# Casts and picks of the message stage in halves of eight columns, with another order of TensorE's work

**Trace summary.** How to read it: one execution, slowest core, us unless ns; L and a number is a source line. 1 busy time by engine, 2 the same in 40 slices (tenths; PEclk the granted TensorE clock), 3 DMA queues, 4 the chain that set the end, 5 groups by cost and what they waited for, 6 DMA issues and landing times. The chain is left out here.

```text
span 3301.2 us, 70238 instructions
## 1 busy us (share of the span) xinstructions
PE 2868.4 (87%) x20200; PEld 2402.7 (73%) x20201; DVE 2425.0 (73%) x5978; ACT 1634.8 (50%) x3211; POOL 743.3 (23%) x733
## 2 busy tenths in 40 slices
PE   4676768888888886999999999987999999599998
PEld 2333357787777776888888888765777777499998
DVE  8788877777776775888888888766666666666665
ACT  3664246666666664222222222475777777633332
POOL 1000025555555553000000000021122122122222
PEclk8897789999999998999999999998999999799999
DMA  2332047777777777999989989300344444566664
GB/s 45 113 115 73 1 136 296 293 289 297 292 293 280 292 290 284 334 328 333 334 320 334 331 328 335 101 0 20 123 163 160 163 177 158 201 201 212 210 214 144
DMA packets 214807, 710.53 MB, mean 215 GB/s; under 512 B 28495, under 2 KB 104313, under 8 KB 189514
## 3 DMA queue, kind: packets, MB, share of 16 engines
q1 hardware_dynamic: 130778, 405.55, 36.2%
q0 software_dynamic: 83952, 304.02, 23.7%
HBM read 383.91 MB, written 340.05 MB: 219 GB/s over the span
## 5 line engine op out<-in xcount | busy, mean ns | idle before, releaser
L1409 PE MATMUL coll_ps_sum<-coll_rows,coll_hot 128*128 128x256 f32 x2940 | 658.5, 381 | 26.4 <-DVE coll_hot L1344 26.2
L1060 PE MATMUL send_ps_msg<-send_parts,send_pick 128*128 128x256 f32 x3584 | 560.2, 301 | 106.6 <-ACT send_msg L1100 98.8
L1409 PEld LDWEIGHTS coll_ps_sum<-coll_rows,coll_hot 128*128 128x128 f32 x2940 | 549.9, 190 | 105.8 <-DVE coll_hot L1344 30.5
L1060 PEld LDWEIGHTS send_ps_msg<-send_parts,send_pick 128*128 128x128 f32 x3584 | 477.6, 199 | 127.5 <-DVE send_pick L963 69.7
L1100 ACT ACTIVATE send_msg<-send_ps_msg 128x1024 f32<-128x1024 f32 x448 | 455.5, 1027 | 228.8 <-PE send_ps_msg L1060 192.9
L915 POOL DMA_INDIRECT messages<-send_msg,send_to x448 | 475.8, 1062 | 365.4 <-ACT send_msg L1100 223.7
L963 DVE TENSOR_SCALAR send_pick<-send_ps_local,edges_down 128x512 fp32r<-128x512 f32 x448 | 334.6, 747 | 199.6 <-PE send_ps_local L1048 164.5
L1344 DVE TENSOR_SCALAR coll_hot<-coll_nodes,coll_rows 128x128 f32<-128x128 f32 x1470 | 394.2, 347 | 2.5 <-DMA coll_rows<-messages 1.1
L1463 ACT ACTIVATE nodes_hid<-coll_ps_turned 128x256 f32 (+1 forms) x98 | 37.6, 383 | 551.5 <-PE coll_ps_turned L1241 551.5
L2005 DVE TENSOR_TENSOR gate_act_lo<-gate_act_h,gate_act_hi 128x512 fp32r<-128x512 f32 x200 | 142.1, 711 | 166.5 <-ACT gate_act_hi L1914 148.3
L2462 PE MATMUL exp_ps_y<-exp_w_hi,exp_hT_hi 128*128 x840 | 244.2, 291 | 7.2 <-DVE exp_hT_lo L2416 7.2
(11 more groups left out here) (324 smaller groups left out, 5795.5 us busy)
## 6 DMA issues: line engine op xcount, KB each, us to landing
coll_rows<-messages SPq DMA_DIRECT2D x98, 1300.0 KB, 7.6
coll_rows<-messages SPq DMA_DIRECT2D x98, 1170.0 KB, 7.6
exp_pay<-regions SPq DMA_DIRECT2D x105, 646.0 KB
send_window<-node_rows SPq DMA_DIRECT2D x112, 128.0 KB
node_rows<-sort_xn SPq DMA_DIRECT2D x25, 512.0 KB, 5.0
coll_own<-node_rows SPq DMA_DIRECT2D x98, 128.0 KB, 4.2
sort_xt<-in_x_dram SPq DMA_DIRECT2D x24, 512.0 KB, 4.3
layers_w<-in_x_dram SPq DMA_DIRECT2D x24, 384.0 KB
```

Source lines behind the costliest of these rows:

```text
L1060: ins = pe.matmul(ps_msg[:, q % 2, a, :], pick[:, q * RUN + a, :], parts[:, s % 2, part, :], start=(part == 0), stop=(part == 1))
L1409: ins = pe.matmul(ps_sum[:, s, 0:D], hot_of(s, j), features(u, j), start=(j == CX), stop=(j == CJ - 1))
```

**Old kernel.**

- median of the timed runs: 3291.89 us (3286.88 to 3292.93)
- profiled execution, its own time: 3303.05 us
- span of the profile: 3301.2 us
- sending stage, first to last start of `keep` (L1100): 465.3 to 1285.0 us
- 970 to 1050 us, inside that stage: PE, DVE, ACT, POOL busy: 69.32, 58.34, 52.03, 47.34 us of 80
- the same stretch: granted TensorE clock, DMA share: 0.96, 0.78

**Task.**

```python
msgs = edge_vals[:, None] * x[edge_col]        # x is the layer-normed input, 12500 x 256
agg = jax.ops.segment_sum(msgs, edge_row, num_segments=n)
h = (1.0 + eps[0]) * x + agg
h = _bn_relu(h @ W1 + b1, g1, be1)
h = _bn_relu(h @ W2 + b2, g2, be2)
...
x = x + layer(_layernorm(x))
x = x + ffn(_layernorm(x))                     # top-1 of eight experts
```

**Modification.** Casts and picks take halves of 8 columns: `ps_local` becomes one buffer of 8 columns in place of two of 4, and a group has two casts of 8 matmuls and two picks of 128x1024 in place of four casts of 4 matmuls and four picks of 128x512. Gathers and the copies by ScalarE stay in quarters. TensorE's order within a group becomes gather, gather, cast, sort, gather, gather, cast, turn. A cast now waits for the pick of the half before it, since there is one buffer. VectorE makes the second half of group i at the start of its group i, and the first half of group i + 1 after the rows of group i + 3. ScalarE takes the sorted numbers after its second copy, not after its first, and the turned ones after its fourth.

```diff
--- before.py
+++ after.py
@@ -838,7 +838,7 @@
         zeros = m.sb("zeros", [P, ROW])
         ps_found = m.ps("ps_found", [P, 512])
         ps_turned = m.ps("ps_turned", [P, 512])
-        ps_local = m.ps("ps_local", [P, 2, RUN, P])
+        ps_local = m.ps("ps_local", [P, QJ // 2, P])
         ps_msg = m.ps("ps_msg", [P, 2, RUN, D])
 
         in_row_ready = m.sem("in_row_ready")
@@ -954,13 +954,13 @@
                         k.vals[:, ds(i, 1), :, :, :].rearrange("p o t v u -> p (o t) v u").unsqueeze(3).to_broadcast(wide),
                         ALU.mult).then_inc(of_slot_ready, 1)
 
-                def picks(i, q):
+                def picks(i, h):
 
                     if later(i, 1):
-                        dve.wait_ge(gathered, QS * (i - 1) + q + 1)
-                    dve.wait_ge(cast_done, QS * i + q + 1)
+                        dve.wait_ge(gathered, QS * (i - 1) + 2 * h + 2)
+                    dve.wait_ge(cast_done, 2 * i + h + 1)
                     dve.sem_inc(dve_turn, 1)
-                    dve.tensor_scalar(pick[:, q * RUN:(q + 1) * RUN, :], ps_local[:, q % 2], k.down[:, 0:1], None,
+                    dve.tensor_scalar(pick[:, h * QJ // 2:(h + 1) * QJ // 2, :], ps_local[:], k.down[:, 0:1], None,
                                       ALU.is_equal).then_inc(pick_ready, 1)
 
                 def meta(i, s, d, turn):
@@ -986,21 +986,17 @@
                 def group(i, s, turn):
                     steps.restart()
                     near, far = (s + 1) % SLOTS, (s + 2) % SLOTS
+                    picks(i, 1)
                     if comes(i, 1):
                         rest(i + 1, near)
-                        picks(i + 1, 0)
                     if comes(i, 3):
                         rows_of(i + 3, (s + 3) % 2)
                     if comes(i, 1):
-                        picks(i + 1, 1)
+                        picks(i + 1, 0)
                     if comes(i, 3):
                         slots_of(i + 3, (s + 3) % 2)
-                    if comes(i, 1):
-                        picks(i + 1, 2)
                     if comes(i, 2):
                         meta(i + 2, far, far % 2, turn if s + 2 < SLOTS else turn + 1)
-                    if comes(i, 1):
-                        picks(i + 1, 3)
 
                 for i in range(2):
                     rows_of(i, i)
@@ -1008,11 +1004,8 @@
                 meta(0, 0, 0, 0)
                 rest(0, 0)
                 picks(0, 0)
-                picks(0, 1)
                 rows_of(2, 0)
-                picks(0, 2)
                 slots_of(2, 0)
-                picks(0, 3)
                 meta(1, 1, 1, 0)
                 all_groups(dve, group)
 
@@ -1038,21 +1031,21 @@
                         pe.wait_ge(localT_ready, i)
                     pe.matmul(ps_turned[0:QJ, 0:P], local[:, d, :], k.ident16[:], start=True, stop=True).then_inc(turned, 1)
 
-                def cast(i, d, q):
-
-                    if q == 0:
+                def cast(i, d, h):
+
+                    if h == 0:
                         pe.wait_ge(localT_ready, i + 1)
-                    if q >= 2 or later(i, 1):
-                        pe.wait_ge(pick_ready, QS * i + q - 1)
-                    for a in range(RUN):
-                        ins = pe.matmul(ps_local[:, q % 2, a, :], k.spread[:, q * RUN + a, :], localT[:, d, :], start=True, stop=True)
+                    if h == 1 or later(i, 1):
+                        pe.wait_ge(pick_ready, 2 * i + h)
+                    for j in range(QJ // 2):
+                        ins = pe.matmul(ps_local[:, j, :], k.spread[:, h * QJ // 2 + j, :], localT[:, d, :], start=True, stop=True)
                     ins.then_inc(cast_done, 1)
 
                 def gather(i, s, q):
 
                     if q == 0:
                         pe.wait_ge(rest_ready, i + 1)
-                    pe.wait_ge(pick_ready, QS * i + q + 1)
+                    pe.wait_ge(pick_ready, 2 * i + q // 2 + 1)
                     if q >= 2 or later(i, 1):
                         pe.wait_ge(kept, QS * i + q - 1)
                     for a in range(RUN):
@@ -1063,30 +1056,24 @@
 
                 def group(i, s, turn):
                     gather(i, s, 0)
+                    gather(i, s, 1)
                     if comes(i, 1):
                         cast(i + 1, (s + 1) % 2, 0)
                     if comes(i, 2):
                         sort(i + 2, s % 2)
-                    gather(i, s, 1)
+                    gather(i, s, 2)
+                    gather(i, s, 3)
                     if comes(i, 1):
                         cast(i + 1, (s + 1) % 2, 1)
-                    gather(i, s, 2)
-                    if comes(i, 1):
-                        cast(i + 1, (s + 1) % 2, 2)
                     if comes(i, 2):
                         turn_local(i + 2, s % 2)
-                    gather(i, s, 3)
-                    if comes(i, 1):
-                        cast(i + 1, (s + 1) % 2, 3)
 
                 sort(0, 0)
                 turn_local(0, 0)
                 sort(1, 1)
                 cast(0, 0, 0)
+                turn_local(1, 1)
                 cast(0, 0, 1)
-                turn_local(1, 1)
-                cast(0, 0, 2)
-                cast(0, 0, 3)
                 all_groups(pe, group)
 
             @block.scalar
@@ -1111,7 +1098,7 @@
                 def take_turned(i, d):
                     act.wait_ge(turned, i + 1)
                     if later(i, 2):
-                        act.wait_ge(cast_done, QS * (i - 1))
+                        act.wait_ge(cast_done, 2 * (i - 1))
                     act.activation(localT[0:QJ, d, :], ps_turned[0:QJ, 0:P], ACT.Copy).then_inc(localT_ready, 1)
 
                 def high(i, s, turn):
@@ -1126,13 +1113,13 @@
                     if comes(i, 1):
                         high(i + 1, (s + 1) % SLOTS, turn if s + 1 < SLOTS else turn + 1)
                     keep(i, s, turn, 0)
+                    keep(i, s, turn, 1)
                     if comes(i, 2):
                         take(i + 2, s % 2)
-                    keep(i, s, turn, 1)
                     keep(i, s, turn, 2)
+                    keep(i, s, turn, 3)
                     if comes(i, 2):
                         take_turned(i + 2, s % 2)
-                    keep(i, s, turn, 3)
 
                 take(0, 0)
                 act.wait_ge(localT_clear, 1)
```

**Forecast.** The prediction took TensorE, the fullest engine, to set the pace of the sending stage (about 820 us, 112 groups). Saving 0.15 us a group over 112 groups gave 17 us less, 3275 us, between 3237 and 3318 us.

**Outcome.** Run time went up by 1.0%.

| | before | after |
|---|---|---|
| median of all timed runs | 3293.79 us (3286.88 to 3296.06) | 3326.21 us (3305.9 to 3341.59) |
| profiled execution, its own time | 3303.05 us | 3325.76 us |
| span of the profile | 3301.2 us | 3324.0 us |
| sending stage, first to last turn of local rows | 822.0 us | 850.4 us |
| period of a group: 10% under, median, mean, 10% over | 5.89, 7.01, 7.38, 9.44 us | 6.24, 7.67, 7.62, 9.18 us |

The kernel became slower: ratio 1.0101, 95% interval 1.0079 to 1.0123, about 32 us. The sending stage alone grew by 28.4 us between the two profiles. A period is the time from one record of the turn of local rows on TensorE (`send_ps_turned`, one a group) to the next; the first and last four are left out. The median moved to 7.67 us, and half of the groups (51%) took between 7.55 and 7.8 us; before, none did.

The account below looks back on a forecast made before the run.

Parts of the forecast that it names:

- The work saved: Sending stage, TensorE's path: fewer gather/cast switches and no wait for a pick two quarters back; 0.15 us a group, 17 us.
- The merged pick: VectorE in the sending stage: two picks merged into one take 1.2 to 1.3 us, saving some 0.2 us a group off the path.
- the slack: Picks under TensorE's gathers: second has about 1 us to spare, first about 1.5 us; neither should bind without a stall.
- VectorE running late: Sending stage: VectorE 1.59 us late, read as an engine's delay passed on where slack is short.
- VectorE's wait of 122.9 us: Waits before picks in 500 us of the sending stage, 1.8 us a group, taken to show VectorE is not full.
- The strongest way to the other side: Sending stage: 1.5 us stalls absorbed less well, TensorE's standing grows 0.25 us a group, 28 us, to 3320 us; slower 0.33.

**Why the prediction was wrong.**

The prediction was 3275 us, between 3237 and 3318 us; measured were 3326.21 us, 1.0% slower and outside the range.

- **The work saved was sized right.** I had counted 0.15 us less a group from fewer switches between gather and cast. With the indirect DMAs taken out of the stage, the quarters took 5.79 us a group and the halves 5.66 us, 0.13 us less, and 12.2 us from first to last group. The merged pick was put at 1.2 to 1.3 us and took 1.28 us; the 0.66 us that this was worked out from is the distance from a pick to another instruction of VectorE, not to the next pick as I read it.

- **The step that failed is the slack.** With a single buffer a cast needs the pick just before it. I laid the new order out with the durations of records and concluded that a pick has 1 to 1.5 us to spare under two gathers, so that no wait would bind without a stall. Instead TensorE waited 70.3 us of the stage at casts for picks, 1.2 us before. A pick starts when TensorE's signal of its cast arrives, not when the cast's record ends, and in this stage the signal is often late. Pairing each semaphore update in the trace with the last record before it of a matmul that raises it, the signal of a cast came on average 0.72 us after the start of that record in the kernel before and 1.11 us in the kernel after (one in ten over 2.6 us), that of a gather 0.87 and 1.21 us; in the stage without indirect DMAs they take 0.23 and 0.29 us. In the kernel after 41% of the casts' signals came over 1 us later than those 0.23 us (19% before), so the spare time was often gone before the pick began.

- **What holds the signals is GpSimd's issuing of indirect DMAs**, as far as runs can show it. Of the casts' signals in the kernel after that fell due while GpSimd ran no indirect DMA and had ended none in the last 0.7 us, 5% came over 0.3 us late; in the 0.7 us behind one, 28%; while one ran, 69% (its first half) and 83% (its second). The data that these DMAs move does not tell these apart: when the signals of the first kind fell due, 14.6 of the 16 DMA engines on average were at a packet of it, and 13.8 when those fell due while one was issued. Taking the indirect DMAs out brought the halves from 7.55 us a group on average to 5.66 us with hardly any wait of TensorE; putting them back with one row a run in place of four brought 7.52 us.

- **I read the sign of it as something else.** Before the prediction the timeline showed a pick at 803.22 us after VectorE had idled for 1.59 us, and I called it VectorE running late. The cast that it waited for had been recorded long before, with GpSimd issuing in between, in the same timeline of the kernel before:

```profile
800.71 0.40 PE L1048 MATMUL send_ps_local<-send_localT,edges_spread 128*128 128x128 f16 x4
...
801.56 0.96 POOL L915 DMA_INDIRECT messages<-send_msg,send_to  x1 [0.56 <-issue]
```

  The cast was over at 801.11 us by its record, 2.1 us before the pick; a cast's signal stands in the trace at 803.08 us, 0.14 us before it. VectorE was on time; the signal was not. VectorE's wait of 122.9 us in 500 us before picks was read as room, where 100.6 us of it ended with a cast's signal.

- **The main cause of the outcome** is that TensorE's signals come up to 2 or 3 us late while GpSimd issues indirect DMAs, and that the kernel after, with its shorter lead of casts over picks and its pairs of gathers, bears this less well. Without indirect DMAs the same halves in the same order waited 1.3 us at casts for picks and were faster than the quarters; with them TensorE waited 70.3 us there. Giving the casts of the kernel before a lead of one pick in place of two, and nothing else, made it 21 us slower (3318.1 us, 116.2 us of waits for picks at casts). Putting its gathers in pairs, with ScalarE's small copies moved to match, made it 24 us slower (3320.76 us). Halves with the single buffer and the gathers apart took 3315.81 us, and the new order of all engines with quarters 3334.44 us. VectorE's new order was not run by itself; that last kernel has it beside the pairs and took 14 us more than the pairs alone. The prices don't add up: together they cost 32 us. In the runs waits move more than they add: with the shorter lead alone, the 98.8 us that gathers had waited for ScalarE were gone. From the first to the last group of the profiles TensorE stood still 43.7 us longer (168.9 for 125.2 us) and was busy 15.3 us less, which makes the 28.4 us by which the stage grew.

- **The strongest way to the other side was named, with its size but not its cause.** The prediction gave 3320 us if single buffering and pairs of gathers absorbed stalls of VectorE or ScalarE less well, and gave a slower kernel a chance of one third. That the lost buffer and the pairs would cost was right; but the stalls were neither engine's own, and a signal of a cast or gather over 0.3 us late is no rare event: while an indirect DMA was issued, most of the casts' signals were.

- **Left open**: by what path the issuing of indirect DMAs holds TensorE's signals, and why half of the groups settle at 7.67 us. I had a ring in mind, a run of four indirect DMAs that holds the next group's first gather, whose copy starts the next run, with pairs of gathers as what makes such runs. But halves with the gathers apart had 77% of their groups at 7.55 to 7.8 us and 76% of the indirect DMAs in runs of four. And a wait of GpSimd for that gather before a group's third indirect DMA left 94% of them in runs of four and took 3384.58 us, with 299 us of waits for that gather, so the ring was never broken. Why pairs of gathers cost is shown by the runs only as a price, not as a mechanism.

**What to carry to other kernels.**

Measure the distance from a producer's record to its consumer's start wherever the consumer was idle, and lay out a new order with that distance, not with the durations of records; an idle time "released by" an engine whose record ended long ago is a late signal, not slack. Where signals are late, a second buffer is worth more than fewer, larger instructions: here the merge saved 12 us of work, and the lead given up cost about 20 us. Before tuning the order around such a stage, take the suspected disturber out in a copy of the stage in the same launch: here it showed at once that 199 of 836 us hang on the indirect DMAs, far more than the 32 us that this change of order moved.

**What the runs showed of the hardware.**

- While GpSimd issued indirect DMAs, TensorE's semaphore updates came up to 2 to 3 us after the matmul that raises them, and then in bursts: in the kernel after, at 804.34, 804.44 and 804.53 us, those of two gathers and a cast whose last matmuls started at 801.42, 802.38 and 804.05 us. Eight matmuls lie between the first two, so at least part of the delay is in the signals and not in the matmuls. Without such DMAs the copy of a gather started 0.32 us after its last matmul began, at the tenth, fiftieth and ninetieth percentile alike.
- TensorE's signals were late, but not those of ScalarE and VectorE: those of ScalarE's copies and VectorE's picks, in the same stage of the kernel before, came 0.01 us after the end of their records, at the tenth and ninety-ninth percentile alike.
- The number of rows hardly mattered: one row of 1040 bytes a run in place of four gave 7.52 us a group, four gave 7.55 us.
- In the experts stage of the kernel before, 105 indirect DMAs were issued beside matmuls, one in 3.7 us on average in place of one in 1.8 us, and none of 185 signals of matmuls came over 0.34 us after its matmul's start. That does not show that issuing is harmless there: only 4 of these signals fell due while one was issued, though 80 did in the 0.7 us behind one.
- An added wait on GpSimd, which in the kernel after was busy for 0.96 to 1.9 us at a time and idle for nearly half of the stage, cost 58 us.
